# A recommender tower with x0 laid out per partition and a reordered instruction stream

### What is the reference?

```python
e = jnp.stack([tbl_0[ids[:, 0]], ..., tbl_15[ids[:, 15]]], axis=1)      # (1024, 16, 16)
A = jnp.repeat(x0, s, axis=1)                                          # (b, s*f, d)
Bm = jnp.repeat(e, f, axis=2).reshape(b, s * f, d)
z = jnp.einsum('bnh,bnd,nk,khd,kd->bkh', A, Bm, alpha, w, hv[..., 0])
h = jnp.concatenate([z.reshape(b, -1), dense_ctx], axis=1)             # 256 + 16
h = jnp.maximum(h @ W_top1 + b_top1, 0.0)                              # 512
h = jnp.maximum(h @ W_top2 + b_top2, 0.0)                              # 256
y = h @ W_top3
```

### Which lines change?

x0 is laid out in HBM once for each of the 128 partitions, so a load of a chunk's three or two groups is one DMA and not eight. Four small loads are issued from ScalarE's queue. Gathers, windows, products and z sums follow one list of steps, in which groups 0 to 2 of chunks 0 and 1 come first, then groups 3 and 4 of both; windows are made two steps ahead, each in a PSUM bank of its own. All look-ups are done for half a batch, the second half during chunks 2 to 4. The layers of a chunk are cut into pieces that stand between z sums. Layer 2 is computed transposed, with its ReLU on ScalarE, and layer 3 on TensorE. The coefficients are summed by more, smaller matmuls. The loops over chunks are unrolled, and the last group's product and sum are split in two.

```diff
+    ORDER = [(0, 0), (0, 1), (0, 2), (1, 0), (1, 1), (1, 2), (0, 3), (1, 3), (0, 4), (1, 4)]
+    ORDER += [(t, g) for t in range(2, T) for g in range(G)]
+    AT_STEP = {step: k for k, step in enumerate(ORDER)}
...
-                src = x0[bass.ds(t, 1), :, gs.start:gs.stop].rearrange("t q g n -> (t q) (g n)")
-                for n in range(R):
-                    place = n // 2 + R // 2 * (n % 2)
-                    sp.dma_start(x_rep[place:place + R * (HI - 1) + 1:R, slot, gs.start:gs.stop, :, :]
-                                 .rearrange("q g c b -> q (g c b)"), src).then_inc(landed, 16)
+                sp.dma_start(x_rep[:, t % 2, gs.start:gs.stop].rearrange("p g c b -> p (g c b)"),
+                             (x0a if gs.start == 0 else x0b)[t]).then_inc(landed[t % 2], 16)
...
-            sp.wait_ge(tab_ready, 1)
-            load_x0(1, 1, range(GA), s_xa[1])
-            load_x0(1, 1, range(GA, G), s_xb[1])
-            with sp.Fori(1, T // 2) as i:
+            for t in (2, 3):
+                sp.wait_ge(x_ready, AT_STEP[t - 2, GA - 1] + 1)
+                load_x0(t, range(GA), s_xa)
+            for t in range(2, T):
+                sp.wait_ge(x_ready, AT_STEP[t - 2, G - 1] + 1)
+                load_x0(t, range(GA, G), s_xb)
...
-            for t in range(T):
-                for s_e, fields in ((s_ea, large_a), (s_eb, large_b)):
+            for t, g in ORDER:
+                if t >= 2:
+                    pool.wait_ge(s_e[g][t % 2], 16 * len(gathered(g)) * (t // 2))
+                for f in gathered(g):
+                    pool.indirect_dma_start(e_sb[:, t, f * D:(f + 1) * D], None, tables[f], ...)
...
-                for k in range(M1):
-                    pe.wait_ge(h1_ready, M1 * t + k + 1)
-                    last = nc.tensor.matmul(flat(hp2[:])[:, 0:N2], h1_sb[:, k, :], w2_sb[:, k, :],
-                                            start=(k == 0), stop=(k == M1 - 1))
+                return nc.tensor.matmul(h2_part(t, block), w2_sb[:, m, block * P:(block + 1) * P], h1_sb[:, m, :],
+                                        start=(m == 0 and (block == 0 or t == T - 1)), stop=(m == M1 - 1),
+                                        skip_group_check=True)
...
+            coefficients(0)
+            for n in (*range(1, NS), 0):
+                spread_ids(n, 1)
+            coefficients(1)
+            look_up(0, 0)
+            window(0, 0)
+            coefficients(2)
+            look_up(1, 0)
+            look_up(2, 0)
+            window(0, 1)
+            window(0, 2)
+            z_sum(0, 0)
...
+            for t, g in ORDER[2 * G:-G]:
+                window(*ORDER[AT_STEP[t, g] + 2])
+                if (t, g) in late:
+                    look_up(late[t, g], 1)
+                z_sum(t, g)
...
+                elif g == 0:
+                    dense1(t - 1)
+                elif g < 3:
+                    layer1(t - 1, g - 1)
+                    if g == 2:
+                        layer3(t - 2)
+                else:
+                    layer2(t - 1, g - 3)
```

More of the change, by code:

```diff
@@ L34 @@
 GA = 3
-FIELDS_A = 10
 LP = 125
@@ L56, with fields_of, tower @@
 GRID = window_grid()
-assert GRID[GA][0] >= FIELDS_A * D - R and GRID[GA - 1][0] + 13 * 3 + 7 + R <= FIELDS_A * D
+def fields_of(g):
+    q0, step = GRID[g]
+    found = {(q0 + 13 * (n // 2) + step * (n % 2) + r) // D for n in range(GF) for r in range(R)}
+    return [f for f in sorted(found) if f < S]
 def small_tables(rows):
     return [(f, n // LP) for f, n in enumerate(rows) if n % LP == 0 and n <= LP * LMAX]
-def tower(nc, ids, small_ids, tables, tab_small, x0, w_top1_z, w_top1_d, w_top2, b_top2, w_top3, dense_t,
+def tower(nc, ids, small_ids, tables, tab_small, x0a, x0b, w_top1_z, w_top1_d, w_top2, b_top2, w_top3, dense_t,
           params, alpha3, pick, identity, small, out):
@@ L69, in tower, with gathered, lookups, act_slots @@
     SLOTS = AT[NS]
[L70 to L90, removed]
+    of_small = [f for f, j in small]
+    def gathered(g):
+        earlier = [f for h in range(g) for f in fields_of(h)]
+        return [f for f in fields_of(g) if f not in of_small and f not in earlier]
+    def lookups(g):
+        return max([of_small.index(f) + 1 for h in range(g + 1) for f in fields_of(h) if f in of_small])
+    assert (NS, G) == (6, 5) and all(gathered(g) for g in range(G))
+    ACT_SLOTS = (6, 10)
+    AHEAD = 6
+    ORDER = [(0, 0), (0, 1), (0, 2), (1, 0), (1, 1), (1, 2), (0, 3), (1, 3), (0, 4), (1, 4)]
+    ORDER += [(t, g) for t in range(2, T) for g in range(G)]
+    AT_STEP = {step: k for k, step in enumerate(ORDER)}
+    def act_slots(half):
+        return range(AT[NS] - ACT_SLOTS[half], AT[NS])
     with ExitStack() as ctx:
@@ L169, in tower @@
         s_xb = [sem("s_xb_0"), sem("s_xb_1")]
-        s_ea = [sem("s_ea_0"), sem("s_ea_1")]
-        s_eb = [sem("s_eb_0"), sem("s_eb_1")]
+        s_e = [[sem(f"s_e_{g}_0"), sem(f"s_e_{g}_1")] for g in range(G)]
         e_pad = sem("e_pad")
@@ L294, in keep_warm, with spread_ids, look_up @@
                     nc.tensor.matmul(flat(hp1[0][:]), zeros[:, 0:P], zeros[:], start=True, stop=True)
[L296 to L307, removed]
-                if n == NS - 1:
[L309 to L313, removed]
+            def spread_ids(n, half):
+                if half:
+                    pe.wait_ge(ids_cast, n + 1)
+                    if n == 0:
+                        pe.wait_ge(coef_ready, 1)
+                nc.tensor.matmul(flat(bc_bank(n)[0:LP]), pick_sb[:, n:n + 1].broadcast_to([NS, LP]),
+                                 ids_rows16[:, half * HB:(half + 1) * HB], start=True, stop=True).then_inc(bc_done, 1)
+            def look_up(n, half):
+                pe.wait_ge(oh_ready, NS + min(n + 1, NS - 1) if half else n + 1)
+                if n == NS - 1:
+                    pe.wait_ge(act_oh_ready, ACT_SLOTS[0] + half * ACT_SLOTS[1])
+                if half * NS + n >= 1:
+                    pe.wait_ge(oh_taken, half * NS + n)
+                for c in range(T2):
                     for j in range(AT[n], AT[n + 1]):
-                        last = nc.tensor.matmul(oh_bank(n, late_part)[:, c, :, :],
-                                                oh_of(n, late_part, j)[:, c * P:(c + 1) * P],
+                        last = nc.tensor.matmul(oh_bank[:, c, :, :], onehot[:, j, c * P:(c + 1) * P],
                                                 tab3[:, j, :, :], start=(j == AT[n]), stop=(j == AT[n + 1] - 1))
@@ new lines, in coefficients, with window, z_pairs @@
+                last.then_inc(coef_done, 1)
+            def window(t, g):
+                k = AT_STEP[t, g]
+                pe.wait_ge(win_ready, k + 1)
+                if k >= 3:
+                    pe.wait_ge(x_ready, k - 2)
+                nc.tensor.transpose(win[k % 3][:, 0, :], e_both[:, t % 2, g].rearrange("p h i r -> p (h i r)"),
+                                    ident[:]).then_inc(win_done, 1)
+            def z_pairs(t, g, zh):
+                for c in range(4):
+                    last = nc.tensor.matmul(z_part(t, zh)[32 * c:32 * c + 32],
+                                            coef[:, g, 4 * zh + c, :, :].rearrange("p h k -> p (h k)"),
+                                            x_sb[:, AT_STEP[t, g] % G, 4 * zh + c, :],
+                                            start=(g == 0 and (zh == 0 or t == T - 1)), stop=(g == G - 1),
+                                            skip_group_check=True)
+                return last
@@ new lines, in z_sum @@
+            def z_sum(t, g):
+                if g == 0 and t >= 2:
+                    pe.wait_ge(z_ready, 1 if t == 2 else t)
+                if g == 0 and t == T - 1:
+                    pe.wait_ge(oh_taken, 2 * NS)
+                pe.wait_ge(x_ready, AT_STEP[t, g] + 1)
+                last = z_pairs(t, g, 0)
+                if (t, g) == (T - 1, G - 1):
+                    last.then_inc(z_done, 1)
+                    pe.wait_ge(x_ready, T * G + 1)
+                    z_pairs(t, g, 1).then_inc(zb_done, 1)
+                else:
+                    z_pairs(t, g, 1).then_inc(z_done, 1)
@@ new lines, in layer1, with last_layer1 @@
+            def layer1(t, half):
+                if half == 0:
+                    pe.wait_ge(z_ready, t + 1)
+                for m in range(2 * half, 2 * half + 2):
+                    layer1_part(t, m, 0)
+                    last = layer1_part(t, m, 1)
+                last.then_inc(h1_done, 1)
+            def last_layer1():
+                t = T - 1
+                pe.wait_ge(z_ready, T)
+                for m in range(M1):
+                    layer1_part(t, m, 0)
+                pe.wait_ge(zb_ready, 1)
+                for m in range(M1):
+                    last = layer1_part(t, m, 1)
+                    if m % 2:
+                        last.then_inc(h1_done, 1)
@@ new lines, in layer2_part, with layer2 @@
+            def layer2_part(t, m, block):
```

(231 more changed lines are left out.)

464 lines of the change are left out of this document (186 added, 278 removed).

### What did one profiled run look like?

How to read it: one execution, slowest core, us unless ns; L and a number is a source line. 1 busy time by engine, 2 the same in 40 slices (tenths; PEclk the granted TensorE clock), 3 DMA queues, 4 the chain that set the end, 5 groups by cost and what they waited for, 6 DMA issues and landing times.

```text
span 208.9 us, 3690 instructions
## 1 busy us (share of the span) xinstructions
PE 104.6 (50%) x1407; PEld 78.7 (38%) x1407; DVE 85.8 (41%) x159; ACT 43.2 (21%) x119; POOL 80.4 (38%) x85
## 2 busy tenths in 40 slices
PE   7427822210000000000000578999999794999594
PEld 3116611100000000000000456778887583787483
DVE  4589500000000000000005199989993847565751
ACT  2290400000000000000000723396351322041202
POOL 4788777777777777777730000000000000000000
PEclk9965885555555555555555589999999998899999
DMA  2999999300000000000000000978869886989700
GB/s 72 240 238 242 246 251 239 104 8 6 6 7 7 6 6 6 6 8 7 6 5 0 3 2 27 264 208 246 245 178 235 235 234 207 260 235 264 201 0 1
DMA packets 9484, 24.87 MB, mean 119 GB/s; under 512 B 3931, under 2 KB 6619, under 8 KB 7422
## 3 DMA queue, kind: packets, MB, share of 16 engines
q1 hardware_dynamic: 6910, 24.02, 43.6%
q0 software_dynamic: 2560, 0.66, 3.4%
HBM read 24.66 MB, written 0.00 MB: 118 GB/s over the span
## 4 chain that ended last, share of the span: by engine, by line
issue 47%; SPq 23%; PE 18%; DVE 8%; DMA 2%; ACT 1%; DVEq 0%
SPq L249 23%; PE eb L315 8%; DVE onehot L479 4%; PE zp L376 2%; DMA x_rep<-in_r_x 2%; PE hp L404 2%; DVE x_sb L537 2%; PE hp L294 2%; PE ea L329 1%; PE hp L394 1%; PE hp L386 1%; PE hp L301 1%; ACT ids_bc L589 1%; DVE x_rep L510 1%; DVE tab L513 0%
## 5 line engine op out<-in xcount | busy, mean ns | idle before, releaser
L284 POOL DMA_INDIRECT e_sb<-in_tbl,ids_sb x80 | 79.9, 999 | 26.0 <-issue 24.1
L315 PE MATMUL eb<-tab,onehot 125*128 125x48 bf16 x320 | 18.5, 200 | 84.3 <-issue 82.0
L315 PEld LDWEIGHTS eb<-tab,onehot 125*128 125x128 bf16 x320 | 14.1, 107 | 91.2 <-issue 87.2
L488 DVE TENSOR_REDUCE e_sb<-eb 128x128 f32<-128x384 f32 (+1 forms) x6 | 2.6, 454 | 92.7 <-remote 86.1
L537 DVE TENSOR_TENSOR x_sb<-x_rep,ea 128x1024 f32<-128x1024 f32 x24 | 28.3, 1216 | 14.7 <-DMA x_rep<-in_r_x 14.7
L376 PE MATMUL zp<-x_sb,coef 128*32 128x128 f32 x640 | 24.0, 281 | 7.4 <-DVE x_sb L537 6.7
L479 DVE TENSOR_SCALAR onehot<-ids_bc,params_sb 125x512 bf16<-125x512 f16 (+1 forms) x75 | 24.4, 393 | 0.2 <-ACT ids_bc L589 0.2
L589 ACT CAST ids_bc<-hp 125x512 f16<-125x512 f32 x8 | 4.3, 602 | 90.2 <-remote 90.2
L376 PEld LDWEIGHTS zp<-x_sb,coef 128*32 128x32 f32 x640 | 15.9, 110 | 14.4 <-DVE x_sb L537 10.5
L537 DVE TENSOR_TENSOR x_sb<-x_rep,eb 128x1024 f32<-128x1024 f32 x16 | 19.0, 1216 | 0.5 <-DMA x_rep<-in_r_x 0.3
L404 PE MATMUL hp<-w_sb,h_sb 128*128 128x256 f32 x64 | 16.9, 410 | 0.0
(11 more groups left out here) (41 smaller groups left out, 63.3 us busy)
## 6 DMA issues: line engine op xcount, KB each, us to landing
x_rep<-in_r_x SPq DMA_DIRECT2D x64, 192.0 KB
x_rep<-in_r_x SPq DMA_DIRECT2D x64, 128.0 KB
e_sb<-in_tbl,ids_sb POOLq DMA_INDIRECT x80
alpha_sb<-in_alpha SPq DMA_DIRECT2D x1, 768.0 KB
w_sb<-in_w_top_z SPq DMA_DIRECT2D x1, 512.0 KB
w_sb<-in_w_top SPq DMA_DIRECT2D x1, 512.0 KB
x_rep<-in_tab_small SPq DMA_DIRECT2D x1, 421.9 KB
alpha_sb<-in_alpha SPq DMA_DIRECT2D x1, 192.0 KB, 2.9
```

Of the source, the lines that this page charges most:

```text
L284: pool.indirect_dma_start(e_sb[:, t, f * D:(f + 1) * D], None, tables[f], bass.IndirectOffsetOnAxis(ids_sb[:, t, f:f + 1], 0))\
L315: last = nc.tensor.matmul(oh_bank(n, late_part)[:, c, :, :], oh_of(n, late_part, j)[:, c * P:(c + 1) * P], tab3[:, j, :, :], start=(j == A ...
```

### What were the times without the change?

| | |
|---|---|
| time, median of 3 | 214.17 us (212.22 to 214.77) |
| the profiled execution, its time / its span | 210.7 us / 208.9 us |
| TensorE matmul busy | 104.6 us (50%) |
| VectorE busy | 85.8 us (41%) |
| ScalarE busy | 43.2 us (21%) |
| GpSimd busy | 80.4 us (38%), all gathers |
| moved by DMA | 24.87 MB |
| mean granted TensorE clock | 0.747 |

### Faster or slower?

The kernel now needs 3.2% more time.

| | before | changed |
|---|---|---|
| time, median of 10 | 213.79 us | 219.58 us |
| ratio to before, 95% interval | | 1.032 (1.028 to 1.037) |
| profiled execution, time / span | 210.7 / 208.9 us | 220.8 / 219.0 us |
| TensorE busy | 104.6 us | 117.3 us |
| VectorE busy | 85.8 us | 82.2 us |

By the medians the change made the kernel slower by 5.8 us (2.7%); the ratio in the table is a little higher (3.2%) because it leaves out, for both kernels, the executions that fell in a slower state of the chip. The two profiles differ by 10.1 us, more than the medians, as the profiled execution of the kernel before is one of its shortest.

The account below looks back on a forecast made before the run. The prediction took a gather-tied stall until about 110 us, then x0 loads, as the bound. It summed 214.2 - 18 (earlier reload) - 4 (tail) - 5 + 1 to 5 (layer 2) = 188 to 192, and said 188 us, range 124 to 206.

Parts of the forecast that it names:

- The stall stays, until about 110 us.: TensorE's long stall at the start, tied to the duration of 80 gathers from one queue, stays until about 110 us.
- The x0 loads are bound by their bytes, 10 us a chunk, so one DMA in place of eight hardly helps.: After the stall, x0 loads set the pace: 6 chunks in 60 us; fewer DMAs hardly shrink it, as the bytes stay.
- The first reload starts at 134.8 us before, and its moving to 110 to 118 us wins 18 us.: Behind the stall, the first x0 reload waits for three products only and starts near the release, about 18 us earlier.
- The tail is shortened by 4 us.: The 14 us behind the last x0 load lose perhaps 4 us by finer pieces and the split last group.
- The transposed layer 2 costs 0.6 us a chunk.: Layer 2 on TensorE: 8 matmuls of 281 ns replace 4 of 410 ns, 0.6 us a chunk, 5 us in all.
- Minus 5 us more in the sum.: The term of -5 in the forecast's sum for the whole kernel, 214.2 - 18 - 4 - 5 + 1 to 5.
- The way to slower that was named, a stream without loops that is starved beyond the gathers' end, 225 us.: Unrolled instruction stream, longer in instructions, is starved beyond the gathers' end, giving 225 us; slower overall had chance 0.08.

### Why was the prediction wrong, and what it had right?

The prediction was 188 us; the changed kernel took 219.6 us and the kernel before 213.8 us. The main cause of the result: the change makes all six look-ups of the small tables for half a batch and leaves the other half for chunks 2 to 4, behind the stall, where TensorE is already full. Before, three of the six were made for the whole batch at the start. That puts 216 look-up matmuls behind chunk 0 in place of 112, and ten one-hots on ScalarE, 1.44 us each, in place of five, with more on VectorE too. From the z copy of chunk 1 to that of chunk 3 the kernel before takes 18.75 us and the changed one 31.3 us. With the late look-ups left out the stretch takes 19.8 us and the kernel 208.6 us: 11.0 us less than the changed kernel, and less than the kernel before. With ScalarE's share alone left out the kernel takes 215.0 us, 4.6 us less.

The late look-ups by themselves only cancel what the new x0 layout wins: alone in the old kernel it takes 11.1 us off (203.5 us against 214.7 us). What makes the sum positive is the rest of the new order. All that the change does beside the x0 layout costs 18.0 us by the profiled spans (201.0 to 219.0 us). An estimate from the traces gives 10.5 us of it to the added look-ups (9.3 us between chunks 1 and 3, net of the look-ups that the kernel before has there, and 1.2 us in chunk 4) and 7.5 us to the order of the other work. By the whole times the added look-ups come out a little smaller, 11.0 - 2.2 = 8.8 us, where 2.2 us is what the kernel before spends there on its own. The look-ups' part is shown by leaving them out; the other part is read from traces, and no run took the new order of the layers alone.

- **The stall stays, until about 110 us.** Right: VectorE's wait ended at 116.9 us in the changed kernel, and the kernel before had its last release at 115.7 us. That the last release follows the gathers was argued, and now is shown: with 40 gathers in place of 80 both kernels are released at 61.7 us, and with the gathers held back the first look-up's rows are taken at once, at 18.8 us.
- **The x0 loads are bound by their bytes, 10 us a chunk, so one DMA in place of eight hardly helps.** Wrong. The step took the pace of the old loads as given by their bytes. The x0 change alone brought the chunks from 8.7 to 12.7 us apart down to 8.28 us, with TensorE busy all the time, and the DMA engines moved up to 410 GB/s in the changed kernel against about 245 GB/s. A queue that is never empty tells that the transfers pace the kernel, not that the form of the transfers is good.
- **The first reload starts at 134.8 us before, and its moving to 110 to 118 us wins 18 us.** This step failed most, as the largest term of the sum. The 134.8 us was a row of the chain of waits and not the first reload, which stands at 129.0 us; it moved to 123.1 us. And nothing came of it: chunk 1's z is copied at 141.2 us before and 141.4 us after, because TensorE and VectorE, each busy about 21 of the 24 us from the release to chunk 1 in both kernels, pace that part, and not x0. The prediction had seen that TensorE was busy 53.8 of 58 us and set that aside. With the fast loads in the old order the first reload stood at 130.1 us and nothing waited for x0, so an earlier one had nothing to win.
- **The tail is shortened by 4 us.** Wrong: from chunk 7's z copy to the end the kernel before takes 7.5 us and the changed one 7.8 us.
- **The transposed layer 2 costs 0.6 us a chunk.** Wrong, as the work that TensorE does for it takes the same time. The prediction multiplied mean durations (281 and 410 ns) by 8 and 4 matmuls, but the profile has 16 and 8 records a chunk, and they overlap. One chunk's layer 2, first in the kernel before, then in the changed one (start, us, engine, line, count):

```profile
136.23 1.99 PE L404 MATMUL hp<-w_sb,h_sb 128*128 128x256 f32 x8
...
143.14 1.98 PE hp L390 x16
```

- **Minus 5 us more in the sum.** The sum also subtracts 5 us for which no reason is given; nothing in the runs stands for it.
- **The missing term.** The sum had no entry for the look-ups moved behind the stall, nor for the new order of the layers. What was there to be read before: 104 more look-up matmuls of about 30 ns, 3 us of TensorE, and five more one-hots of two 0.72 us instructions each, 7 us of ScalarE, put where TensorE was already busy for 53.8 of 58 us. The 9 to 10.5 us measured lie near the sum of the two, which is partly luck: the times of two engines need not add up, and 3.0 us are TensorE's lower clock, which the reading of matmuls and one-hots doesn't contain.
- **The way to slower that was named, a stream without loops that is starved beyond the gathers' end, 225 us.** It did not happen: the last release came at 116.9 us against 115.7 us, and behind chunk 3 TensorE is busy 37.95 of 38.5 us. That 225 us is near the 219.6 us measured is luck.

By the profiled spans, from the old kernel with the new x0 layout (201.0 us) to the changed kernel (219.0 us): up to chunk 1, -0.8 us; chunk 1 to 3, 18.8 to 31.3 us, +12.5; chunk 3 to 7, 32.5 to 38.5 us, +6.0; the tail, +0.3. The 6.0 us are three chunks that each take 0.68 us longer, the last late look-up (1.2 us), and chunk 7, which takes 10.5 us in place of 7.7. The 0.68 us a chunk can be read from TensorE's rows of one chunk, 8.28 us in the old order and 8.96 us in the new: layer 3, now on TensorE, takes 0.37 us, windows and z sums, which now stand one by one between other work, 0.60 us more, layer 1, cut in two, 0.10 us more, layer 2 0.06 us more, and the dense part 0.45 us less.

Open: what holds TensorE or its signals while gathers run. The runs show when it ends, not by which part of the chip, nor whether the issuing on GpSimd or the transfers matter. Open too is why chunk 7 takes 2.8 us longer.

### What carries over to other kernels?

- Before an order is changed to start the main loop sooner, count on each engine what it leaves for the stretch in which that engine is full. An instruction moved out of a stretch where its engine waits anyway, into one where it doesn't, is no longer free: here the late look-ups cost 11 us, and the 14.4 us of one-hots among them on ScalarE cost 4.6 us.
- A transfer rate read from a trace is the rate of that form of transfer. Try one load that spans all 128 partitions before the bytes are taken as the bound.
- A change made of several parts is best timed in parts: here one part won 11 us and the rest lost 16 to 18.
- A mean duration of overlapping instructions times their count is not their cost. Take the time from the start of the first to the start of what comes next.

### What did the runs show of the hardware?

While GpSimd issued indirect gathers (one each 1.25 us), look-ups of short bf16 matmuls on TensorE came through at a crawl, at times one in 2.1 to 2.8 us, and VectorE was released tens of microseconds after the recorded matmuls: 40 matmuls that stand at 16.6 to 20.3 us released it at 67.7 us. The same 40 take 1.78 us and release VectorE at once when no gather runs. In both kernels the last release comes behind the gathers' end, 9 us after the last issue has ended in the kernel before and 12 us in the changed one. The Trainium skill's "SBUF — State Buffer", section "SBUF: two separate sides", says that within the engine side only the port pair shared by VectorE and GpSimd contends, and that TensorE never waits on anyone there. No run here looked at the ports; that TensorE was held up while gathers ran is what the runs show, by whatever way.

When ScalarE's one-hots made TensorE wait in chunks 2 and 3, the granted clock of that stretch was 0.89 of 2.4 GHz: from 155 to 160 us TensorE was busy for 2.5 of 5 us, and from 160 to 166 us the granted clock was 0.50, that is 1.2 GHz. With the one-hots left out it was 1.00, and the same 451 matmuls kept TensorE busy for 24.6 us in place of 27.7. So the wait cost more than its own length. The waits for x0 in the kernel before did the same: after one of them layer 2 took 3.08 us in place of 1.99 (at 177.3 us). The mean over the whole span says little of this, as most of it is the stall: two executions of the changed kernel with a mean granted clock of 0.98 and 0.96 took 219.0 and 219.1 us, and one with 0.733 took 219.4 us.
